# Three-phase window attention: where the weight set-up of phases 1 and 2 and the gather of the bias tables stand in the start of the kernel

## The edit

The matmuls of the set-up of phases 1 and 2 leave their place ahead of iteration 4. The ten bias products stand in `project` of block 2, the two offsets in `project` of block 3 and the two centring products in `project` of block 4, in columns 400 and up of the bank of `project`, whose product takes 392. The four folded matrices are made one each in `var2` of blocks 2 to 5, in the columns behind 392 of its bank. DVE adds up the biases ahead of `residual1` of blocks 2, 3 and 4, and ACT copies the folded matrices and scales the weights (five copies a phase) ahead of `log_var2` of blocks 2 to 5. The gather moves from ahead of iteration 3, with TensorE's wait for ACT's copies of it, to ahead of iteration 4, behind value and query product of block 0. The set-up of phase 0 keeps its work but has other banks. The helpers `scale_weights`, `fold_biases` and the offset products take their columns from the new table; the diff is cut there.

```diff
-        SPARE = [b for b in range(8) if b not in FRONT]
-        BACK = [b for b in range(8) if b not in FRONT + (HOME["value"], HOME["qk"], HOME["qk"] + 1)]
-        FOLD, BIASES = ((SPARE[4], 0), (BACK[0], 0), (BACK[0], 320)), (SPARE[5], BACK[1], BACK[1])
-        SPREAD, GATHER = (*SPARE[0:4], SPARE[0]), (SPARE[1], SPARE[2])
+        VALUE, QK = HOME["value"], HOME["qk"]
+        BACK = [b for b in range(8) if b not in FRONT + (VALUE, QK, QK + 1)]
+        PROJECT = HOME["project"]
+        FOLD, BIASES = (VALUE, 0), ((QK + 1, 0), (PROJECT, 400), (PROJECT, 400))
+        SPREAD, GATHER = (QK, BACK[1], BACK[2], BACK[0], QK), (BACK[1], BACK[2])
+        RIDES = {2: (1, "wp"), 3: (1, "w2ab"), 4: (1, "w2c"), 5: (2, "wp")}
...
+            def keep_folded():
+
+                act.wait_ge(fold_mm, 1)
+                at, o = FOLD
+                m = bank[at]
+                act.activation(wp[:, 0], m[0:OR, o:o + HI], ACT.Copy, scale=1.0 / C).then_inc(folded, 1)
+                act.activation(w2ab[:, 0], m[:, o + HI:o + 2 * HI], ACT.Copy, scale=1.0 / C).then_inc(folded, 1)
+                act.activation(w2c[:, 0], m[:, o + 2 * HI:o + 2 * HI + R], ACT.Copy, scale=1.0 / C).then_inc(folded, 1)
+
+            def keep_rider(j):
+
+                t, key = RIDES[j.n]
+                act.wait_ge(var2_mm, gv(j, 1, 1))
+                m = home("var2")[:, 0, TOK:512]
+                if key == "wp":
+                    ins = act.activation(wp[:, t], m[0:OR, 0:HI], ACT.Copy, scale=1.0 / C)
+                elif key == "w2ab":
+                    ins = act.activation(w2ab[:, t], m[:, 0:HI], ACT.Copy, scale=1.0 / C)
+                else:
+                    ins = act.activation(w2c[:, t], m[:, 0:R], ACT.Copy, scale=1.0 / C)
+                ins.then_inc(folded, 1)
...
             def first_weights():
-                scale_weights(0)
-                keep_folded(0)
-                keep_gathered()
-
-            def late_weights():
-                keep_folded(1)
-                scale_weights(1)
...
             def log_var2(j):
+                if j.n in RIDES:
+                    keep_rider(j)
+                if j.n in (3, 4):
+                    scale_weights((j.n - 2,))
                 log_var(j, var2_mm, home("var2"), va2, rs2_done, va2_done)
...
-            sweep(iteration, {3: first_weights, 4: late_weights})
+            sweep(iteration, {3: first_weights, 4: keep_gathered})
...
             def late_biases():
-                fold_biases(1)
-                fold_offsets(1)
                 mask_bias(0, COLUMN)
...
                 dve.wait_ge(proj_mm, gv(j, 1, 1))
+                if j.n == 2:
+                    fold_biases(1)
+                elif j.n == 3:
+                    offset_biases(1)
+                elif j.n == 4:
+                    centre_biases(1)
...
+            def biases_of(k):
+
+                for t in SETS[k]:
...
+            def fold(t, key, to):
+
+                if key == "wp":
+                    return mm(to[0:OR, 0:HI], wpT[0:C, t], center[0:C, 0:HI], start=True, stop=True)
+                if key == "w2ab":
+                    return mm(to[:, 0:HI], w2abT[0:C, t], center[0:C, 0:HI], start=True, stop=True)
+                return mm(to[:, 0:R], w2cT[:, t], center[:, 0:R], start=True, stop=True)
+
+            def fold_weights():
+
+                pe.wait_ge(const_in[0], 16)
+                pe.wait_ge(weights_in[0], 16)
+                biases_of(0)
+                m, o = bank[FOLD[0]], FOLD[1]
+                fold(0, "wp", m[:, o:o + HI])
+                fold(0, "w2ab", m[:, o + HI:o + 2 * HI])
+                fold(0, "w2c", m[:, o + 2 * HI:o + 2 * HI + R]).then_inc(fold_mm, 1)
...
+                if j.before(1):
+                    pe.wait_ge(const_in[1], 16)
...
                     pe.wait_ge(folded, KEPT[j.t])
                 ready()
+                if j.n == 2:
+                    pe.wait_ge(weights_in[1], 16)
+                    biases_of(1)
+                elif j.n == 3:
+                    add_offsets(1)
+                elif j.n == 4:
+                    fold_offsets(1)
...
                 pe.wait_ge(sq2_done, gv(j, 1, 1))
                 ready()
+                if j.n in RIDES:
+                    fold(*RIDES[j.n], home("var2")[:, 0, TOK:512])
                 summed(home("var2"), sq2[:, :]).then_inc(var2_mm, 1)
...
 
             def first_setup():
                 spread_index(4)
-                fold_weights(0)
+                fold_weights()
+
+            def first_offsets():
+                add_offsets(0)
+                fold_offsets(0)
+                pe.wait_ge(folded, 3)
+                pe.wait_ge(bp_folded, 1)
 
             def gathers():
                 gather()
-                add_offsets(0)
-                fold_offsets(0)
                 pe.wait_ge(gat_done, 2)
-                pe.wait_ge(folded, 3)
-                pe.wait_ge(bp_folded, 1)
-
-            def late_setup():
-                fold_weights(1)
-                add_offsets(1)
-                fold_offsets(1)
-                pe.wait_ge(bp_folded, 2)
-                pe.wait_ge(folded, 7)
-                pe.wait_ge(const_in[1], 16)
 
             pe.wait_ge(one_ready, 1)
             for p in range(4):
                 spread_index(p)
-            sweep(iteration, {2: first_setup, 3: gathers, 4: late_setup})
+            sweep(iteration, {2: first_setup, 3: first_offsets, 4: gathers})
```

More of the change, by code:

```diff
@@ L486, in _, with scale_weights @@
                 act.activation(index[:, k], idx[:, k], ACT.Copy).then_inc(index_done, 1)
-            def scale_weights(k):
-                act.wait_ge(bias_mm, k + 1)
-                for t in SETS[k]:
+            def scale_weights(ts):
+                act.wait_ge(bias_mm, 2 if ts[0] else 1)
+                for t in ts:
                     ga, ga2 = cols[0:R, t, GA1:GA1 + 1], cols[0:R, t, GA2:GA2 + 1]
@@ L514, in first_weights @@
             def first_weights():
-                scale_weights(0)
-                keep_folded(0)
-                keep_gathered()
-            def late_weights():
-                keep_folded(1)
-                scale_weights(1)
+                scale_weights(SETS[0])
+                keep_folded()
             act.wait_ge(zeroed, 1)
@@ L693, in fold_biases @@
                 for t in SETS[k]:
-                    m, o = bank[BIASES[t]], 8 * t
+                    m, o = bank[BIASES[t][0]], BIASES[t][1] + 8 * t
                     dve.tensor_tensor(cols[0:R, t, BV:BV + 1], cols[0:R, t, BV:BV + 1], m[0:R, o + 2:o + 3], ALU.add)
@@ L699, in fold_biases, with offset_biases @@
                     dve.sem_inc(bias_added, 1)
-            def fold_offsets(k):
+            def offset_biases(k):
                 ts = SETS[k]
@@ L705, in fold_offsets, with centre_biases @@
                 for t in ts:
-                    m = bank[BIASES[t]]
-                    last = dve.tensor_tensor(cols[0:R, t, BP:BP + 1], cols[0:R, t, BP:BP + 1], m[0:R, 32 + t:33 + t], ALU.add)
+                    m, o = bank[BIASES[t][0]], BIASES[t][1]
+                    last = dve.tensor_tensor(cols[0:R, t, BP:BP + 1], cols[0:R, t, BP:BP + 1], m[0:R, o + 32 + t:o + 33 + t], ALU.add)
                 chain(last)
                 dve.sem_inc(bp_added, 1)
+            def centre_biases(k):
+                ts = SETS[k]
                 dve.wait_ge(bp_folded_mm, k + 1)
                 for t in ts:
-                    n, m = 2 if t < NPH - 1 else 1, bank[BIASES[t]]
-                    last = dve.tensor_scalar(cols[0:R, t, BP:BP + n], m[0:R, 40 + 2 * t:40 + 2 * t + n], 1.0 / C, None, ALU.mult)
+                    n, m, o = 2 if t < NPH - 1 else 1, bank[BIASES[t][0]], BIASES[t][1] + 40 + 2 * t
+                    last = dve.tensor_scalar(cols[0:R, t, BP:BP + n], m[0:R, o:o + n], 1.0 / C, None, ALU.mult)
                 chain(last)
@@ L728, in _ @@
             line_values(1)
-            fold_offsets(0)
+            offset_biases(0)
+            centre_biases(0)
             def late_biases():
-                fold_biases(1)
-                fold_offsets(1)
                 mask_bias(0, COLUMN)
@@ L885, in _ @@
             mm = pe.matmul
[L886 to L892, removed]
+            def biases_of(k):
+                for t in SETS[k]:
+                    o, m = BIASES[t][1] + 8 * t, bank[BIASES[t][0]]
                     be1, be2 = cols[0:R, t, BE1:BE1 + 1], cols[0:R, t, BE2:BE2 + 1]
@@ L913, in add_offsets @@
                 for t in ts:
-                    last = mm(bank[BIASES[t]][0:R, 32 + t:33 + t], wpn[:, t], cols[0:R, t, BV:BV + 1], start=True, stop=True)
+                    o = BIASES[t][1] + 32 + t
+                    last = mm(bank[BIASES[t][0]][0:R, o:o + 1], wpn[:, t], cols[0:R, t, BV:BV + 1], start=True, stop=True)
                 last.then_inc(bp_mm, 1)
@@ L921, in fold_offsets @@
                 for t in ts:
```

(3 more changed lines are left out.)

## The computation

```python
# one block (phase); 6 heads of width 8, windows of 7 x 7, hidden width 192
def block(x, g1, b1, wqkv, bqkv, wp, bp, table, g2, b2, w1, c1, w2, c2):
    y = partition(roll(layernorm(x) * g1 + b1))          # 64 windows x 49 tokens an image
    q, k, v = split_heads(y @ wqkv + bqkv)
    s = (q * 8 ** -0.5) @ k.T + table[rel_index]         # + mask where shifted
    x = x + unroll(merge(softmax(s) @ v @ wp + bp))
    return x + gelu((layernorm(x) * g2 + b2) @ w1 + c1) @ w2 + c2
x = block(block(block(x, *L0), *L1_window), *L1_shifted)
```

## Where the time went without the edit

| | |
|---|---|
| time, median of 3 runs (lowest to highest) | 735.35 us (734.55 to 739.15) |
| profiled execution, its time | 734.33 us |
| span of its slowest core (7); of all cores | 732.5 us; 729.2 to 732.5 us |
| busy share of core 7: PE, ACT, DVE, POOL | 96%, 81%, 75%, 61% |
| granted TensorE clock of core 7, mean | 0.976 |
| granted clock, core 7, at 40-45, 45-50, 50-55, 55-60 us | 0.50, 0.50, 0.50, 0.98 |
| granted clock, core 6, in the same stretches | 0.50, 0.85, 1.00, 0.67 |
| POOL before `xn` of block 1 (34.14 us): idle, released by | 12.86 us, PE psum L983 |
| DVE before the first masking of `bias` (42.35 us): idle, released by | 0.25 us, DVE weights L713 |
| DVE before `KT` of block 0: last idle, before V of block 0 (33.15 us) | 1.30 us, PE psum L999 |

### One profiled run, no edit

The page is one execution under the profiler, slowest core; times in us unless marked ns, Lnnn a source line. Parts: engine busy times, 40 slices in busy tenths (PEclk is TensorE's granted clock), DMA queues, the critical chain, the costliest instruction groups (busy, mean ns, idle before and its releaser), DMA issues.

```text
span 732.5 us, 26586 instructions; the slowest of 8 cores (729.2 to 732.5 us)
## 1 busy us (share of the span) xinstructions
PE 700.2 (96%) x10326; PEld 478.4 (65%) x10326; DVE 551.4 (75%) x984; ACT 590.3 (81%) x907; POOL 449.7 (61%) x457
## 2 busy tenths in 40 slices
PE   3989899999999999999999999999999999999986
PEld 1567576766766766766776677667667666666642
DVE  2368878787788788787888887878877887887731
ACT  2335678898898897898898988989978888887884
POOL 2247566667657667766667677676666676576530
PEclk9959889999999999999999999999999999999997
DMA  8430000001001000001000000000010010011010
GB/s 173 117 71 15 15 16 30 15 17 41 23 27 39 26 23 28 18 20 30 16 17 30 16 27 23 16 30 16 17 43 24 24 43 27 25 35 36 24 46 25
DMA packets 19853, 23.95 MB, mean 33 GB/s; under 512 B 5656, under 2 KB 18901, under 8 KB 19605
## 3 DMA queue, kind: packets, MB, share of 16 engines
q1 hardware_dynamic: 19291, 21.80, 11.0%
q10 hardware_dynamic: 442, 0.46, 0.2%
HBM read 5.65 MB, written 2.60 MB: 11 GB/s over the span
## 4 chain that ended last, share of the span: by engine, by line
PE 92%; issue 3%; DVE 2%; DMA 1%; POOL 1%; ACT 1%; ACTq 0%; DVEq 0%; POOLq 0%
PE psum L1026 17%; PE psum L1013 15%; PE psum L1043 10%; PE psum L952 9%; PE psum L999 5%; PE psum L1098 5%; PE psum L1058 5%; PE psum L983 5%; PE psum L1087 5%; PE psum L1112 4%; PE psum L1077 4%; PE psum L962 2%; PE psum L1102 2%; DMA idx<-in_L_conv_rel_index 1%; DVE S L756 1%
## 5 line engine op out<-in xcount | busy, mean ns | idle before, releaser
L417 POOL TENSOR_TENSOR S<-S,mx 98x588 f32<-98x588 f32 x192 | 229.4, 1195 | 142.2 <-DVE mx L770 142.0
L584 ACT ACTIVATE E<-psum 113x588 f32<-113x588 f32 x192 | 126.7, 660 | 72.1 <-PE psum L1026 71.3
L1026 PEld LDWEIGHTS psum<-consts,S 98*113 98x113 f32 x1152 | 134.8, 180 | 70.8 <-issue 70.7
L756 DVE TENSOR_TENSOR S<-psum,bias 98x588 f32<-98x588 f32 x192 | 143.2, 767 | 48.1 <-PE psum L1013 47.6
L1026 PE MATMUL psum<-consts,S 98*113 98x98 f32 x1152 | 152.0, 269 | 1.0 <-DVE Qbd L792 0.8
L770 DVE TENSOR_REDUCE mx<-S 98x12 f32<-98x588 f32 x192 | 141.6, 758 | 1.7
L1013 PE MATMUL psum<-Kbd,Qbd 64*98 64x147 f32 x1536 | 134.8, 301 | 1.3 <-DVE S L756 0.8
L1013 PEld LDWEIGHTS psum<-Kbd,Qbd 64*98 64x98 f32 x1536 | 100.8, 163 | 50.7 <-issue 47.4
L400 POOL TENSOR_TENSOR Kbd<-KT,consts 128x588 f32<-128x588 f32 x96 | 112.4, 1171 | 0.0
L429 POOL TENSOR_TENSOR xn<-X,rs 113x343 f32<-113x343 f32 (+3 forms) x112 | 62.9, 587 | 65.9 <-issue 37.5
L822 DVE TENSOR_TENSOR oT<-psum,rsum 96x392 f32<-96x392 f32 x96 | 53.6, 560 | 51.4 <-DMA rsum<-inverse 51.1
(11 more groups left out here) (78 smaller groups left out, 845.9 us busy)
## 6 DMA issues: line engine op xcount, KB each, us to landing
rsum<-inverse SPq DMA_DIRECT2D x96, 122.5 KB, 2.2
out<-X SPq DMA_DIRECT2D x32, 73.5 KB, 1.8
bias<-bias SPq DMA_DIRECT2D x15, 112.5 KB
X<-in_x SPq DMA_DIRECT2D x2, 686.0 KB, 8.1
weights<-in_weights SPq DMA_DIRECT2D x1, 1278.0 KB, 10.0
X<-in_x SPq DMA_DIRECT2D x4, 171.5 KB, 7.0
X<-in_x SPq DMA_DIRECT2D x2, 343.0 KB, 8.5
weights<-in_weights SPq DMA_DIRECT2D x1, 639.0 KB, 7.9
```

Of the source, the lines that this page charges most:

```text
L417: pool.tensor_tensor(s, s, m, ALU.subtract).then_inc(sub_done[half][wh], 1)
L584: act.activation(e, s, ACT.Exp).then_inc(exp_done[half][wh], 1)
L756: dve.tensor_tensor(strided(S[:, b, w, 0, 0, 0:1], [[KEYS, 2], [2 * KEYS, 2 * HP], [1, N]]), strided(home(f"scores{half}{wh}")[0:MQ, 0, 0: ...
L1026: last = pe.transpose(to[0:M2, n // 4, 128 * (n % 4):128 * (n % 4) + MQ], strided(S[:, j.mod(2), w, h, 0, 0:1], [[1, M2]]), ident[0:MQ, 0:MQ])
```

## A guess before measuring

It took mutual waits of VectorE, GpSimd and TensorE to bound 35 to about 80 us, TensorE alone from 100 us. -6.3 + 4.9 + 0.5 = -0.9 us, from 735.35 to about 734.4 us; predicted 734.3 us, range 730 to 738 us.

## On the chip

About level: a run takes 0.45% more time than it did.

The changed kernel takes 739.1 us (median of 10 runs, 736.85 to 742.85) against 735.44 us before; the ratio is 1.0045, with a 95% interval of 1.0028 to 1.0063. In its profiled execution (737.36 us) the cores span 729.4 to 735.6 us, where those of the kernel before spanned 729.2 to 732.5 us.

A forecast was written before the change was run, and what follows sets the result against it.

The forecast's parts named there:

- 4.9 us of moved matmuls: Iterations 8 to 11: the same matmuls come back, 4.25 us plus about 0.6 us for offset and centring products.
- TensorE alone sets the pace from 100 us on: From 100 us on: TensorE is the only limit, busy 595.95 of 600 us, without slack for moved matmuls.
- the fourth iteration's value product starts 6.3 us earlier: Start: late set-up of 6.86 us leaves TensorE, so iteration 4 begins its value product about 6.3 us earlier.
- TensorE's wait for ScalarE's copies of the gather: Behind the moved gather, ahead of iteration 4: TensorE must wait some 0.6 us for ScalarE's copy.
- the gather and the first block's products to change places at no cost: Start: the gather's 3.75 us only change places with block 0's value and query products.
- the low clock takes little of the start's gain: Pipeline filling: a falling clock takes little; cores at 1.00 and 0.50 reached iteration 6's value product at 67.18 and 66.79 us.
- the clock stays full in iterations 8 to 11: Iterations 8 to 11: moved offset and centring products counted at full clock, about 4.9 us for all moved matmuls.
- 0.5 us covers the new waits: Iterations 8 to 11: 0.5 us allowed for waits from five ScalarE scalings, about 1.5 us, and short VectorE adds.

The follow-up runs named there:

- the deferral alone: The changed kernel with the gather put back ahead of iteration 3, the set-up of phases 1 and 2 still deferred: 738.57 us, ratio 1.0016.

## Afterwards

### Why the prediction was wrong

The forecast was 734.3 us, a gain of 0.9 us made of 6.3 us won at the start, 4.9 us of moved matmuls and 0.5 us of waits. The kernel takes 739.1 us, ratio 1.0045 (1.0028 to 1.0063). The main cause of the loss is what iterations 8 to 11 pay for the deferred set-up, 9.6 us where 5.4 us had been counted: TensorE's own moved products 4.8 us, a fall of its clock behind the ten bias products in a row about 2.5 us, waits behind ScalarE's weight scalings about 1.8 us, and 0.5 us for slower variance products. The start won 7.7 us in the profile: 3.7 us by the beginning of iteration 4, where 6.3 us had been forecast and a late raise of the clock took most of the rest, 2.0 us in iterations 4 to 6, and 2.0 us in iteration 7, whose length differs by up to 7 us between cores of one kernel with a low clock that may fall into it, so that this last part may be chance. (Iteration n runs from the start of its value product to the next one's; times are means of the eight cores.)

- **That TensorE alone sets the pace from 100 us on.** Right: in the kernel before, iterations 8 to 11 took 13.91 to 13.94 us on the mean of the cores, and the moved products came back at full price. Their pieces in the chain are 2.62 us for the ten bias products, 0.48 and 0.49 us for offsets and centring, and 0.31, 0.36, 0.21 and 0.31 us for the four folded matrices, 4.8 us, against 4.9 us forecast.

- **That the fourth iteration's value product starts 6.3 us earlier.** This step failed in size: it started 3.7 us earlier (38.34 against 42.04 us). TensorE's wait for ScalarE's copies of the gather, 0.75 us, was as forecast (0.6 us); but the forecast took the gather and the first block's products to change places at no cost. The traces show TensorE at half rate until its clock first rises, at 26.7 to 29.4 us before the change and at 33.7 to 35.8 us after it: two passes of 392 columns for the variance stand in the kernel before's chain with 1.31 us at 25.63 us and with 0.66 us at 34.78 us. Moved in front of the raise, the value, query and key, centring and variance products of iteration 3 took 6.11 us in place of 3.18 us. With the gather put back ahead of them and the rest of the change kept, the value product of iteration 4 came at 36.29 us, 2.05 us sooner. With the gather moved and the set-up of phases 1 and 2 left ahead of iteration 4, the kernel took 739.1 us, ratio 1.0028 (1.0011 to 1.0045), and iteration 3 was 2.4 us longer on the five cores whose clock rose late than on the three where it rose early. The raise itself came some 6 us later, as the gather did: on 57 of the 64 cores of all eight profiles, in either order, it lay between 0.2 us ahead of the gather's first product and 3.1 us behind it. Whether the gather brings it, and why it came 4.2 to 4.5 us ahead of a moved gather on the other seven cores, no run shows.

- **That the low clock takes little of the start's gain.** Right for the filling of the pipeline, as far as the traces show: iterations 4 to 6 took 35.90 us in place of 37.88 us, while the mean stretch at the low clock in iterations 3 to 6 fell from 15.4 to 3.8 us a core. From 40 to 55 us the clock had been low for 11.0 us a core in the mean before (6.5 to 15.0 us) and was low for 3.5 us after (2.1 to 6.8 us), and by the 1.98 us of iterations 4 to 6 that was worth 2 us at the most.

- **That the clock stays full in iterations 8 to 11.** This step failed: the sum counts the moved matmuls at full clock and has no term for a fall. In the profile of the changed kernel all eight cores fell to half clock (granted 0.50) 2 to 4 us behind the start of the ten one-column products, for 3.4 or 6.8 us, in a stretch where TensorE has no slack (busy 592.35 of 600 us on core 0). No core fell in iterations 10 and 11, where TensorE waited behind the scalings, and with the scalings spread six of eight still fell in iteration 8. Iteration 8 took 18.5 us with the short fall and 20.1 us with the long one; the cores of a second execution that escaped took 17.0 us, so the fall costs 1.5 or 3.1 us. With the same ten products two in each of five blocks (and offsets, centring and scalings in the blocks behind them), iteration 8 took 14.94 us on all eight cores with no low clock in it, iterations 8 to 15 took 3.7 us less, and the kernel took 736.31 us, ratio 0.9995.

- **That 0.5 us covers the new waits.** Undersized: with what else came on top of the moved products they were about 2.3 us. Three times the variance product behind a folded matrix took 0.84 us in place of 0.66 us, 0.5 us in all. In the chain of core 0 TensorE stood 0.62 and 0.66 us in iterations 10 and 11 for PSUM banks whose readers, ScalarE's two variance reads, had been put back 1.55 us by five scalings in a row. With one scaling in each of ten blocks, iterations 10 and 11 became 0.82 and 0.92 us shorter, 1.74 us in all, and iterations 12 to 15 stayed as they were (56.17 us against 56.12 us).

With the gather back in its place, the products spread and the scalings spread, all three together, the kernel took 734.16 us against 739.73 us for the changed kernel on the same chip, with ratios to the kernel before of 0.9945 (0.9921 to 0.9969) and 1.0022 (1.0005 to 1.0039). The late raise, the fall of the clock and the waits behind the scalings thus account for 5.6 us, and what is left of the change is a gain. Each of the three alone, on the same chip, gave 738.57 us (gather put back), 736.31 us (products spread) and 738.46 us (scalings spread); by the times only the products spread is beyond the scatter, and the other two rest on the traces. The two comparisons of the changed kernel, 1.0045 and 1.0022, were made at different times, the kernel before taking 735.44 and 737.87 us in them, and their intervals overlap. The metric takes the slowest of eight cores, and how often a core meets a low clock, near 80 to 95 us and behind the burst, differs between executions; but a wider spread of the cores is not the loss: side by side on one chip the slowest core was 8.8 us behind the fastest with the change and 8.4 us without it, in the mean of the executions, while the mean core rose from 732.0 to 733.9 us.

### What to carry to other kernels

Work moved from a start full of waits into a saturated stage was paid here in full, with 4.8 us, and in more than its own matmuls, with 9.6 us in all: hand it over in pieces that the stage can take, here two products and one scaling a block in place of ten and five, which was worth 3.7 us (about 2.5 us of it the clock's) and 1.7 us of those iterations. Before two pieces of an early program change places, compare the duration of one and the same matmul early and late. If it halves somewhere, as the variance pair's did here from 1.31 to 0.66 us, see which of the two stands ahead of that moment (here the same four groups took 6.11 us in place of 3.18 us), and look in the new trace whether the moment has moved too, as here from 26.7 to 29.4 us to 33.7 to 35.8 us. And ask of each helper operation on another engine which PSUM bank its engine would have emptied next: five scalings in a row, 1.55 us, cost TensorE 0.62 and 0.66 us of waits.

### What the runs showed of the hardware that was not expected

The granted clock in the windows reads 1.00 also before TensorE's first raise, while the same pair of matmuls takes twice as long as later (1.31 and 0.66 us of the chain), so the column doesn't show the slow start. The windows of core 0 after, at the time of the slow products of iteration 3:

```profile
25.00:30.00 5.00, 4.34 (x40) 3.33 (x44) 1.17 (x5) 1.64 (x4) 0.00 (x0) 1.00 0.68 177
30.00:35.00 5.00, 5.00 (x33) 1.56 (x21) 3.51 (x6) 0.00 (x0) 3.88 (x5) 1.00 0.89 229
```

Nor is the moment of the raise fixed by the kernel: with the gather moved it came by 29.4 us on 3 of 8 cores with nothing deferred and on 3 of 8 with the scalings spread, on 1 of 8 in the second profile of the changed kernel, and on none in its first or with the products spread; iteration 3 then takes 7.3 us in place of 10.1 to 11.4 us (13.9 us in place of 16.3 us where the late set-up stands in it). On all other cores, with the gather moved or not, the raise came between 0.2 us ahead of the gather's start and 3.1 us behind it.

The gather, whose five parts use 32 rows of output each, shows the low rate as well. Its first nine products on core 6 of the kernel before, where the clock rose 2.8 us behind the gather's start, and on core 6 with nothing deferred and the gather moved, where it had risen before:

```profile
26.60 2.58 PE L941 MATMUL psum<-oh_lo,tables 128*32 128x490 f32 x9
```

```profile
29.93 1.38 PE L976 MATMUL psum<-oh_lo,tables 128*32 128x490 f32 x9
```

The whole gather took 4.68 us on the first of these cores and 3.31 us on the second.

Before the falls in iteration 8 the windows of core 0 show TensorE busy without a gap (5.00 of 5 us); the ten one-column products, 2.6 us long, had started 2 to 5 us before the clock fell. With ten in a row the fall is there on 24 of the 32 cores of four profiles (8 and 4 of the changed kernel's two, 6 with the deferral alone, 6 with the scalings spread); with two at a time it is there on none of 16.
